# A four-network GNN kernel: relation counts from scans along the sorted edges in place of one-hot matmuls, and the first relation pass as a weighted gather

## The edit

`count_relations` and `relation_pass` are gone. A new stage, `weigh_relations`, runs between the plan and `align_edges`. It lays the edges out as 128 runs of 1662 consecutive edges, one to a partition, and marks where an edge has the destination of its neighbour. For each relation a scan forwards and a scan backwards count the edges of the relation with the same destination before and behind each edge; counts that cross from one partition to another are found by a short scan over transposed end counts. The reciprocal is stored to HBM as one float for an edge, `align_edges` fetches it as a fifth array, and the first relation pass becomes a `gather_pass` like the second. The in-degree for the second network now comes out of its message pass: a column of ones beside the 64 message columns, so that the matmul and the add work on 65 columns for a step.

```diff
+def weigh_relations(nc, mem, dram):
+    ctx = ExitStack()
+    W = EDGE_COLS
+    with ctx:
+        sb = lambda name, shape, dt=F32: ctx.enter_context(nc.sbuf_tensor(f"norm_{name}", shape, dt))
+        dst_i = sb("dst_i", [P, W], I32)
+        typ_i = sb("typ_i", [P, W], I32)
+        dst_f = sb("dst_f", [P, W])
+        typ_f = sb("typ_f", [P, W])
+        beside_i = sb("beside_i", [P, 4], I32)
+        beside = sb("beside", [P, 4])
+        same = sb("same", [P, W + 1])
+        in_end = sb("in_end", [P, 2, W])
+        mask = sb("mask", [P, W])
+        before, behind = in_end[:, 0, :], in_end[:, 1, :]
+        total = sb("total", [P, W])
+        ends = sb("ends", [P, 4, R])
+        whole = sb("whole", [P, 1])
+        across = sb("across", [R, 4 * P])
+        run = sb("run", [R, 2, P + 1])
+        carried = sb("carried", [P, 2 * R])
+        ends_ps = ctx.enter_context(nc.psum_tensor("norm_ends_ps", [R, 4 * P], F32))
+        carried_ps = ctx.enter_context(nc.psum_tensor("norm_carried_ps", [P, 512], F32))
+        sem = mem.sems
+        loaded, chain, counted, turned, stored = sem["load"], sem["dve_chain"], sem["dve_done"], sem["pe_done"], sem["store"]
+        cleared = sem["made"]
+        runs = lambda name: dram[name][0:EDGES_P].rearrange("(p c) -> p c", p=P)
+        block = ctx.enter_context(nc.Block())
+        @block.sync
+        def _(sp):
+            sp.dma_start(dst_i[:, :], runs("dst")).then_inc(loaded.sem, 16)
+            sp.dma_start(typ_i[:, :], runs("typ")).then_inc(loaded.sem, 16)
+            sp.wait_ge(cleared.sem, cleared.at(1))
+            sp.dma_start(beside_i[1:P, 0:2], runs("dst")[0:P - 1, W - 2:W]).then_inc(loaded.sem, 16)
+            sp.dma_start(beside_i[0:P - 1, 2:4], runs("dst")[1:P, 0:2]).then_inc(loaded.sem, 16)
+            sp.wait_ge(counted.sem, counted.at(3))
+            sp.dma_start(dram["norm"].rearrange("(p c) -> p c", p=P), total[:, :]).then_inc(stored.sem, 16)
+            sp.wait_ge(stored.sem, stored.at(16))
+        @block.tensor
+        def _(pe):
+            pe.wait_ge(counted.sem, counted.at(1))
+            for a in range(4):
+                ins = nc.tensor.transpose(ends_ps[:, a * P:(a + 1) * P], ends[:, a, :], mem.ident[:, :])
+            ins.then_inc(turned.sem, 1)
+            pe.wait_ge(counted.sem, counted.at(2))
+            nc.tensor.transpose(carried_ps[:, 0:R], run[:, 0, 0:P], mem.ident[0:R, 0:R])
+            nc.tensor.transpose(carried_ps[:, R:2 * R], run[:, 1, 1:P + 1], mem.ident[0:R, 0:R]).then_inc(turned.sem, 1)
+        @block.vector
+        def _(dve):
+            link = Links(chain)
+            nc.vector.memset(beside_i[:, :], -1).then_inc(cleared.sem, 1)
+            nc.vector.memset(run[:, :, :], 0.0).then_inc(*link.next())
+            dve.wait_ge(loaded.sem, loaded.at(64))
+            nc.vector.tensor_copy(dst_f[:, :], dst_i[:, :]).then_inc(*link.next())
+            nc.vector.tensor_copy(typ_f[:, :], typ_i[:, :]).then_inc(*link.next())
+            nc.vector.tensor_copy(beside[:, :], beside_i[:, :]).then_inc(*link.next())
+            dve.wait_ge(*link.done())
+            nc.vector.tensor_tensor(same[:, 1:W], dst_f[:, 1:W], dst_f[:, 0:W - 1], ALU.is_equal).then_inc(*link.next())
+            nc.vector.tensor_tensor(same[:, 0:1], dst_f[:, 0:1], beside[:, 1:2], ALU.is_equal).then_inc(*link.next())
+            nc.vector.tensor_tensor(same[:, W:W + 1], dst_f[:, W - 1:W], beside[:, 2:3], ALU.is_equal).then_inc(*link.next())
+            nc.vector.tensor_tensor(whole[:, :], dst_f[:, 0:1], dst_f[:, W - 1:W], ALU.is_equal).then_inc(*link.next())
+            nc.vector.tensor_scalar(mask[:, :], typ_f[:, :], 1.0, None, ALU.add).then_inc(*link.next())
+            dve.wait_ge(*link.done())
+            for side, edge in ((0, W - 1), (1, 0)):
+                nc.vector.scalar_tensor_tensor(in_end[:, side, :], dst_f[:, :], dst_f[:, edge:edge + 1], mask[:, :],
+                                               ALU.is_equal, ALU.mult).then_inc(*link.next())
+            nc.vector.tensor_tensor(ends[:, 2, :], bc(whole[:, 0], 1, R), bc(same[:, 0], 1, R), ALU.mult).then_inc(*link.next())
+            nc.vector.tensor_tensor(ends[:, 3, :], bc(whole[:, 0], 1, R), bc(same[:, W], 1, R), ALU.mult).then_inc(*link.next())
+            dve.wait_ge(*link.done())
+            for side in range(2):
+                for r in range(R):
+                    nc.vector.tensor_scalar(mask[:, :], in_end[:, side, :], float(r + 1), None, ALU.is_equal, ALU.add,
+                                            accum_out=ends[:, side, r:r + 1]).then_inc(*link.next())
+                    dve.wait_ge(*link.done())
+            dve.sem_inc(counted.sem, 1)
+            dve.wait_ge(turned.sem, turned.at(1))
+            nc.vector.tensor_copy(across[:, :], ends_ps[:, :]).then_inc(*link.next())
+            dve.wait_ge(*link.done())
+            nc.vector.tensor_tensor_scan(run[:, 0, 1:P + 1], across[:, 2 * P:3 * P], across[:, 0:P], 0.0, ALU.mult,
+                                         ALU.add).then_inc(*link.next())
+            nc.vector.tensor_tensor_scan(run[:, 1, P - 1::-1], across[:, 4 * P - 1:3 * P - 1:-1], across[:, 2 * P - 1:P - 1:-1], 0.0,
+                                         ALU.mult, ALU.add).then_inc(*link.next())
+            dve.wait_ge(*link.done())
+            dve.sem_inc(counted.sem, 1)
+            dve.wait_ge(turned.sem, turned.at(2))
+            nc.vector.tensor_copy(carried[:, :], carried_ps[:, 0:2 * R]).then_inc(*link.next())
+            nc.vector.memset(total[:, :], -1.0).then_inc(*link.next())
+            dve.wait_ge(*link.done())
+            for r in range(R):
+                nc.vector.tensor_scalar(mask[:, :], typ_f[:, :], float(r), None, ALU.is_equal).then_inc(*link.next())
+                dve.wait_ge(*link.done())
+                nc.vector.tensor_tensor_scan(before, same[:, 0:W], mask[:, :], carried[:, r:r + 1], ALU.mult,
+                                             ALU.add).then_inc(*link.next())
+                nc.vector.tensor_tensor_scan(in_end[:, 1, ::-1], same[:, W:0:-1], mask[:, ::-1], carried[:, R + r:R + r + 1], ALU.mult,
+                                             ALU.add).then_inc(*link.next())
+                dve.wait_ge(*link.done())
+                nc.vector.tensor_tensor(before, before, behind, ALU.add).then_inc(*link.next())
+                dve.wait_ge(*link.done())
+                nc.vector.tensor_tensor(before, before, mask[:, :], ALU.mult).then_inc(*link.next())
+                dve.wait_ge(*link.done())
+                nc.vector.tensor_tensor(total[:, :], total[:, :], before, ALU.add).then_inc(*link.next())
+                dve.wait_ge(*link.done())
+            nc.vector.reciprocal(total[:, :], total[:, :]).then_inc(*link.next())
+            dve.wait_ge(*link.done())
+            dve.sem_inc(counted.sem, 1)
+            link.close()
+    loaded.passed(64), cleared.passed(1), counted.passed(3), turned.passed(2), stored.passed(16)
...
 def align_edges(nc, mem, dram):
...
-                    for a, array in enumerate(arrays + [dram["ew"]]):
-                        out = raw_i[:, j, a, :] if a < 3 else raw_w[:, j, :]
+                    for a, array in enumerate(arrays + [dram["ew"], dram["norm"]]):
+                        out = raw_i[:, j, a, :] if a < 3 else raw_w[:, j, a - 3, :]
...
-                    dve.wait_ge(gathered[j].sem, gathered[j].at(64) + 64 * i)
+                    dve.wait_ge(gathered[j].sem, gathered[j].at(80) + 80 * i)
...
                     nc.vector.tensor_copy(mem.ew[:, cols], ps[j][:, 3 * P:4 * P])
+                    nc.vector.tensor_copy(mem.norm[:, cols], norm_ps[j][:, 0:P])
                     nc.vector.tensor_copy(mem.src_i[:, cols], ps[j][:, P:2 * P])
...
-                    nc.tensor.transpose(ps[j][:, 3 * P:4 * P], raw_w[:, j, :], mem.ident[:, :]).then_inc(turned.sem, 1)
+                    nc.tensor.transpose(ps[j][:, 3 * P:4 * P], raw_w[:, j, 0, :], mem.ident[:, :])
+                    nc.tensor.transpose(norm_ps[j][:, 0:P], raw_w[:, j, 1, :], mem.ident[:, :]).then_inc(turned.sem, 1)
...
-def count_relations(nc, mem, dram):
...
-def add_and_build(nc, mem, dve, i, j, ps, onehot, drel_now, weight_now, lag):
+def add_and_build(nc, mem, dve, i, j, ps, onehot, drel_now, weight_now, lag, width=C):
...
-        columns = mem.acc[:, bass.ds(tiles[u] * C, C)]
-        nc.vector.tensor_tensor(columns, columns, ps[j % RING][:, u * C:(u + 1) * C], ALU.add).then_inc(added.sem, 1)
+        columns = mem.acc[:, bass.ds(tiles[u] * width, width)]
+        nc.vector.tensor_tensor(columns, columns, ps[j % RING][:, u * width:(u + 1) * width], ALU.add).then_inc(added.sem, 1)
...
-def relation_pass(nc, mem, dram, tag="rel", lag=4):
...
 def message_pass(nc, mem, dram, tag="msg", lag=4):
+    W = C + 1
...
-        messages = sb("messages", [P, 2, GROUP * C])
+        messages = sb("messages", [P, 2, GROUP, C + 1])
...
```

(139 more changed lines are left out.)

1 line of the change is left out of this document (removed).

## What the kernel has to compute

```python
def rgcn_conv(x, src, dst, edge_type, W, root, bias):
    seg = edge_type * N + dst
    msg = x[src]
    sums = jax.ops.segment_sum(msg, seg, num_segments=R * N)
    cnt = jax.ops.segment_sum(jnp.ones((src.shape[0],), x.dtype), seg, num_segments=R * N)
    mean = (sums / jnp.maximum(cnt, 1)[:, None]).reshape(R, N, C)
    agg = jnp.einsum('rnc,rcd->nd', mean, W)
    return agg + x @ root + bias
...
# second network: the bias b2 is summed once for every edge of a node
h = jax.nn.relu(x @ W1.T + b1)
messages = h @ W2.T + b2
agg = jax.ops.segment_sum(messages, dst, num_segments=node_features.shape[0])
gi = agg @ w_ih.T + b_ih
```

## Baseline

| | |
|---|---|
| measured, median of 3 runs | 18911.53 us (18910.41 to 18920.58) |
| span of the profiled execution | 18867.9 us |
| PE busy | 11675.8 us (62%) |
| DVE busy | 8363.6 us (44%) |
| ACT busy | 3081.3 us (16%) |
| POOL busy | 11953.7 us (63%) |
| q0 (indirect DMAs): packets, MB, share of 16 engines | 398224, 441.00, 14.9% |

### One profiled run, no edit

One profiled execution on the slowest core, in us unless ns is written; L12 is line 12 of the kernel. 1 busy time (PEld: TensorE's weight loads), 2 busy tenths in 40 slices (PEclk: granted clock), 3 DMA queues, 4 the chain that ended last, 5 costly groups with the idle time before them and its releaser, 6 DMA issues. The chain is left out here.

```text
span 18867.9 us, 262406 instructions
## 1 busy us (share of the span) xinstructions
PE 11675.8 (62%) x52581; PEld 10269.5 (54%) x52582; DVE 8363.6 (44%) x36945; ACT 3081.3 (16%) x8612; POOL 11953.7 (63%) x12452
## 2 busy tenths in 40 slices
PE   3788888633336888874444453333533337989996
PEld 2378887333335777763444333333433335888886
DVE  5444443333333333315666523333233333777877
ACT  0023332000001222220000000000100002555553
POOL 1067776377775777716777657777477772666664
PEclk9999999999998877855555555555555555555555
DMA  0111112111113222211111211112111111111113
GB/s 18 47 34 26 26 26 32 60 26 26 26 26 32 39 39 39 39 8 31 26 26 26 24 25 26 26 26 25 23 26 26 26 26 23 32 32 32 33 32 29
DMA packets 597083, 553.53 MB, mean 29 GB/s; under 512 B 310495, under 2 KB 370824, under 8 KB 596872
## 3 DMA queue, kind: packets, MB, share of 16 engines
q0 software_dynamic: 398224, 441.00, 14.9%
q1 hardware_dynamic: 198650, 110.69, 2.2%
HBM read 474.25 MB, written 76.52 MB: 29 GB/s over the span
## 5 line engine op out<-in xcount | busy, mean ns | idle before, releaser
L482 POOL DMA_INDIRECT gin_rows<-node_table,gin_index_now x5280 | 5013.7, 950 | 2464.3 <-issue 1603.3
L607 PE MATMUL gin_ps<-gin_rows,gin_onehot 128*128 128x64 f32 x10560 | 2599.6, 428 | 3957.4 <-DMA gin_rows<-node_table,gin_index_now 3957.4
L482 POOL DMA_INDIRECT rel_rows<-relation_table,rel_index_now x3524 | 3336.3, 947 | 2248.7 <-ACT rel_index_now L502 1193.8
L607 PEld LDWEIGHTS gin_ps<-gin_rows,gin_onehot 128*128 128x128 f32 x10560 | 2351.3, 328 | 4222.6 <-DMA gin_rows<-node_table,gin_index_now 4222.6
L533 DVE TENSOR_TENSOR acc<-acc,gin_ps 128x64 f32 x5280 | 1136.3, 215 | 3839.1 <-PE gin_ps L607 3838.2
L1543 POOL DMA_INDIRECT sheaf_rows<-sheaf_table,sheaf_index_now x1792 | 1857.4, 1037 | 1229.0 <-ACT sheaf_index_now L1648 680.6
L482 POOL DMA_INDIRECT msgp_rows<-message_table,msgp_index_now x1764 | 1666.8, 945 | 705.2 <-issue 518.7
L533 DVE TENSOR_TENSOR acc<-acc,rel_ps 128x64 f32 x3520 | 767.9, 218 | 2551.5 <-PE rel_ps L607 1483.6
L544 DVE TENSOR_SCALAR gin_onehot<-iota,gin_drel_now,gin_weight_now 128x128 f32<-128x128 f32 x5280 | 1848.2, 361 | 0.2 <-issue 0.2
L607 PE MATMUL rel_ps<-rel_rows,rel_onehot 128*128 128x64 f32 x3520 | 865.0, 427 | 1375.1 <-DMA rel_rows<-relation_table,rel_index_now 1375.1
L607 PEld LDWEIGHTS rel_ps<-rel_rows,rel_onehot 128*128 128x128 f32 x3520 | 783.9, 328 | 1456.2 <-DMA rel_rows<-relation_table,rel_index_now 1271.8
(11 more groups left out here) (329 smaller groups left out, 20666.8 us busy)
## 6 DMA issues: line engine op xcount, KB each, us to landing
gin_rows<-node_table,gin_index_now POOLq DMA_INDIRECT x5280
rel_rows<-relation_table,rel_index_now POOLq DMA_INDIRECT x3524
relation_table<-rel_table SPq DMA_DIRECT2D x52, 1024.0 KB
sheaf_rows<-sheaf_table,sheaf_index_now POOLq DMA_INDIRECT x1808
msgp_features<-in_features SPq DMA_DIRECT2D x1764, 16.0 KB
msgp_rows<-message_table,msgp_index_now POOLq DMA_INDIRECT x1764
node_table<-mlp_staged SPq DMA_DIRECT2D x52, 128.0 KB
sheaf_table<-shf_staged SPq DMA_DIRECT2D x26, 192.0 KB
```

The source lines that it names most:

```text
L482: nc.gpsimd.indirect_dma_start(out=rows[:, slot * width:(slot + 1) * width], out_offset=None, in_=table, in_offset=bass.IndirectOffsetOnAx ...
L607: ins = nc.tensor.matmul(ps[j % RING][:, u * C:(u + 1) * C], onehot[:, slot, :], rows[:, slot * C:(slot + 1) * C], start=True, stop=True)
```

## On the chip

Faster: a run takes 1.7% less time than it did.

The kernel after takes 18587.28 us (median of 4 runs, 18585.62 to 18588.0), the kernel before 18910.97 us beside it: a ratio of 0.983, 95% interval 0.9816 to 0.9844, so 324 us less. The forecast was 18603 us, 309 us less.

What follows compares the result with a forecast made beforehand. It took serial setup stages and, in the passes, POOL's issue of gathers to bound the kernel. Terms -520 + 195 + 28 - 12 = -309 us gave 18603 us, 8 times in 10 between 18480 and 18660.

Steps and rivals of the forecast that it cites:

- The counting stage gives back 520 us: Counting stage between alignment and relation nodes: it stands alone on the path, so removing it gives back 520 us.
- The new stage takes 195 us: New stage on the same path, VectorE in series: passes, scans, reciprocal, loading, storing, transposes and waits take 195 us.
- The fifth array of the alignment takes 28 us: Alignment: 16 more indirect DMAs at 1.25 us each, plus some copies and transposes, add 28 us.
- The first relation pass keeps its pace, and only 12 us go, by four gathers and a shorter start and end: First relation pass: gather issue keeps 1760 steps at 2200 us despite less TensorE work; only 12 us go.
- The message pass keeps its pace with 65 columns: Message pass: pace unchanged, since TensorE is 85% busy at clock 0.78 and one column in 65 does not fill the rest.
- The fear that the clock would fall further there and TensorE set the pace: Message pass: TensorE sets a pace 20% below POOL's, adding 440 us, for 19040 us; slower kernel given 0.02.
- The clock might stay up for longer, for up to 100 us more in the node stages behind the message pass: Node stages behind the message pass: less early work may keep TensorE's clock up longer, gaining up to 100 us.

## Afterwards

### Why the prediction was right

The main cause of the measured 324 us: the counting stage (521 us, VectorE and TensorE in step, GpSimd and DMA idle) stood alone on the path, and a stage of 181 us on VectorE took its place. With the counting alone left out, everything behind it starts 513 us earlier; with the new stage alone left out of the kernel after, 180 us earlier. The alignment gives back 23 us, and the lighter relation pass gives nothing.

- **The counting stage gives back 520 us.** Right, within 3 us. The trace of before has it from 174 to 695.6 us. Left out alone, all but its three memsets, it moved the start of the next stage by 513 us and the kernel's time by 503 us (ratio 0.9736, 0.972 to 0.9753). With the stage gone altogether, in the kernel after, the next stage starts 4.4 us behind the alignment's last instruction, where it started 521.7 us behind it: 517 us.
- **The new stage takes 195 us.** Right in kind, 14 us high. It runs from 51 to 232 us. The scans were priced at 58 us and take 58.6, the reciprocal at 10.7 and takes 10.5, the 16 compares with an accumulator at 32 and take 31 with the reads of the accumulator. The price of a scan had been drawn from one of 98 columns (361 ns) as 2 ns a column over 160. The scan of 1662 columns took 3680 ns, which makes it 2.1 ns a column over some 150. Two terms were too high. The adds, multiplies, plain compares and a few others were priced at 65 to 75 us and take 64, mainly since a compare by a constant takes 1.03 us and not 1.94. Loading, storing, transposes and waits were put at 25 us and leave 17: the first work on the data comes 7.7 us into the stage, and the next stage 4.3 us behind the end of the reciprocal. The Trainium skill, in "DVE: opcode table, instruction layouts, handler registers and perf-mode slots" (Datapath and trigger behaviour), says that the built-in `tensor_tensor_scan` runs at half throughput. The trace agrees: 3.68 us a scan beside 1.89 us for an add of two tensors of the same shape.
- **The fifth array of the alignment takes 28 us.** 5 us high. The trace has the alignment at 124.3 us before (50.9 to 175.2) and 147.4 after (231.7 to 379.1), so 23. Sixteen issues at 1.25 us are 20 of these.
- **The first relation pass keeps its pace, and only 12 us go, by four gathers and a shorter start and end.** The mechanism was right, and the 12 us did not come. With the pass alone replaced, it took 2237.5 us for 2235.5 and the kernel 1.0004 times as long (0.9994 to 1.0014), while TensorE's work in it fell from 1906 to 863 us. GpSimd issues one indirect DMA every 1.25 us, 0.94 us of work and 0.31 us between two, as long as the other engines are through with a slot in time. The proof is a quarter of the gathers left out, in one execution of each kernel: the new pass went from 2239 to 1683 us, in proportion, while the old one stopped at 1845.5 us with TensorE 99% busy. So with a quarter of GpSimd's issues gone the old pass gave 390 us and the new one 556. The change turned work into reserve, not into time. Of the 12 us, the pass did start 3.3 us sooner behind the start of its node stage (302.1 us in place of 305.4). Its end was not shorter: 26.9 us from the last gather's start to the next stage, 25.8 before. And two gathers were 1.257 us apart in place of 1.253, which over 1760 is 6 us and eats the four gathers saved (5 us). From the start of the node stage ahead of the pass to the start of the next one it is 2540.9 us in before, 2539.6 with the pass alone replaced, and 2545.8 and 2540.6 in two traces of after.
- **The message pass keeps its pace with 65 columns.** Right: 2221.2 us from first to last gather before, 2230.8 and 2223.0 in two traces of after. The fear that the clock would fall further there and TensorE set the pace did not come true: the granted clock of that pass was 0.78 before and 0.79 in both traces of after.
- **The clock might stay up for longer, for up to 100 us more in the node stages behind the message pass.** It did not. TensorE did some 1290 us less work ahead of the message pass (250 of counting, 1043 in the first pass), and in both kernels its granted clock fell below 1.00 within 36 us of that pass's first gather (at 5904.5 us before, 5599.1 after). The windows of the kernel before, then of the kernel after:

```profile
5900.00:5920.00 20.00, 9.64 (x48) 8.31 (x48) 4.52 (x24) 3.48 (x8) 11.82 (x13) 1.00 0.18 42
5920.00:5940.00 20.00, 16.25 (x96) 14.43 (x96) 5.51 (x30) 3.58 (x9) 15.12 (x17) 0.83 0.23 41
```

```profile
5580.00:5600.00 20.00, 13.48 (x59) 11.44 (x58) 7.19 (x28) 4.03 (x10) 0.92 (x1) 1.00 0.18 48
5600.00:5620.00 20.00, 12.12 (x60) 10.98 (x61) 1.52 (x8) 2.81 (x6) 15.13 (x17) 0.90 0.22 42
```

The fall comes at the same place of the program, not at the same time, and over the 560 us from 5940 us before and from 5640 us after the granted clock is 0.78 in both. The node stage between the last gather of the message pass and the first gather of the next pass is 445 us long before and 442 after, with the granted clock at 0.51, the level of 1.2 GHz, in both:

```profile
8125.70:8570.90 445.20, 295.52 (x1161) 235.23 (x1161) 110.07 (x208) 133.27 (x247) 0.90 (x1) 0.51 0.06 11
```

```profile
7829.90:8271.70 441.80, 290.35 (x1137) 230.30 (x1137) 108.71 (x201) 129.91 (x219) 0.99 (x2) 0.51 0.05 10
```

The terms as measured give -517 + 181 + 23 = -313 us, and the relation nodes start 313 us earlier in both traces of after (at 383.5 and 384.0 us in place of 696.9). The forecast had -309, in which 14 and 5 us too much for the new stage and the alignment nearly cancel the 3 and 12 us that the other two terms promised too much. That the sum is closer than its terms is luck. The medians say 324 and 321. The last 8 to 11 us are within what executions of the same code differ by: the stretch behind the last gather pass, the same in all kernels, took between 3246 and 3279 us.

### What to carry to other kernels

Price a change by what each stage waits for. A stage in which GpSimd issues one gather per step at 1.25 us does not get faster when 1000 us of TensorE work leave it; fewer gathers help, as one run with a quarter of them left out shows. Whether larger ones do was not tried. Where a serial setup stage must exist, count its instructions times the length of the longest free dimension: 16 scans, 16 accumulating compares and 24 adds and multiplies of 1662 columns made 135 of the 181 us here, and read from rows of the old trace (one of the same length, or a short one as a fixed part and a slope) their prices held within 3%. Compares of one tensor with a constant and no accumulator ran at nearly twice that rate (1.03 us in place of 1.89), so price them from a row of their own kind.

### What the runs showed of the hardware

TensorE's busy time in a trace is not the least that its work needs: the same 8801 instructions of the old relation pass were busy for 1906 us when the pass waited for gathers, and for 1832 us when a quarter of the gathers was left out and it did not.

The time that the trace gives a gather on GpSimd (0.944 to 0.950 us) ends before the rows are there. The Trainium skill, in "Perfetto Trace Analysis" (DMA Instruction — SWDGE (GPSIMD)), says that the profiler's end for such a DMA is the end of writing its descriptors. The trace of the kernel after agrees. The fourth gather of its first relation pass ends at 690.3 us, GpSimd goes on to the next 0.3 us later, and TensorE, which waits for these four, starts 1.6 us behind that end:

```profile
689.38 0.94 POOL L524 DMA_INDIRECT rel_rows<-relation_table,rel_index_now  x1 [0.30 <-issue]
...
691.90 1.97 PE L649 MATMUL rel_ps<-rel_rows,rel_onehot 128*128 128x64 f32 x8 [12.87 <-DMA rel_rows<-relation_table,rel_index_now]
```

Near the end of the first relation pass, in both kernels, the DMA engines are far busier for less data. Two windows of the first pass of the kernel before, then one of the kernel after:

```profile
3100.00:3180.00 80.00, 59.06 (x273) 57.74 (x274) 28.97 (x169) 22.02 (x74) 60.41 (x64) 1.00 0.54 23
3180.00:3220.00 40.00, 26.07 (x123) 25.50 (x122) 12.39 (x72) 9.36 (x31) 18.87 (x20) 1.00 0.88 20
```

```profile
2860.00:2880.00 20.00, 5.90 (x24) 5.34 (x24) 5.34 (x26) 0.22 (x1) 13.37 (x15) 1.00 0.92 20
```

The usual figures in the relation passes are a DMA share of 0.14 to 0.15 at 26 GB/s. The last steps hold padding whose edges all read the same row; whether that is why was not tried. Rows also land more slowly there. In the first pass of the kernel after the last gather starts at 2901.6 us, and the last two groups of TensorE, which wait for four gathers each, start behind it and 6.8 us apart, where four issues take 5.0:

```profile
2915.43 1.97 PE L649 MATMUL rel_ps<-rel_rows,rel_onehot 128*128 128x64 f32 x8 [4.66 <-DMA rel_rows<-relation_table,rel_index_now]
...
2922.19 1.97 PE L649 MATMUL rel_ps<-rel_rows,rel_onehot 128*128 128x64 f32 x8 [4.79 <-DMA rel_rows<-relation_table,rel_index_now]
```

So at the end of the pass the landing of rows and not the issue sets the pace.

What makes an issue 944 ns in the old first pass and 949 to 951 in a weighted one stays open. It goes with VectorE's work (one-hots of 0.29 us in the old pass, of 0.36 us in the weighted passes), but no run changed that alone.
